# Reordering ScalarE's tile loop, row statistics and sync-queue traffic in a fused attention and mixture-of-experts kernel

**Profiler page.** The page is one execution under the profiler, slowest core; times in us unless marked ns, Lnnn a source line. Parts: engine busy times, 40 slices in busy tenths (PEclk is TensorE's granted clock), DMA queues, the critical chain, the costliest instruction groups (busy, mean ns, idle before and its releaser), DMA issues.

```text
span 1020.5 us, 22864 instructions
## 1 busy us (share of the span) xinstructions
PE 940.0 (92%) x8250; PEld 619.0 (61%) x8250; DVE 585.0 (57%) x1071; ACT 520.7 (51%) x931; POOL 485.2 (48%) x413
## 2 busy tenths in 40 slices
PE   4979999999999768999979999999999999999994
PEld 3435555555556445666757776767666666767672
DVE  5879898989877765775545543333333333333332
ACT  4667888888888765634434532323232332323230
POOL 6467777777776553257845103323232323323232
PEclk9989999999999998999989999999999999999998
DMA  9688998899986446479998657667666666666653
GB/s 318 194 237 226 278 284 198 260 271 295 267 248 167 124 135 197 156 259 349 373 380 268 232 127 108 105 106 100 114 97 107 102 100 107 104 107 103 110 77 50
DMA packets 233008, 189.85 MB, mean 186 GB/s; under 512 B 169795, under 2 KB 170310, under 8 KB 232774
## 3 DMA queue, kind: packets, MB, share of 16 engines
q1 hardware_dynamic: 213424, 144.56, 51.2%
q0 software_dynamic: 17792, 42.74, 22.0%
q10 hardware_dynamic: 1686, 1.09, 0.4%
HBM read 61.30 MB, written 91.40 MB: 150 GB/s over the span
## 4 chain that ended last, share of the span: by engine, by line
PE 64%; DVE 12%; ACT 9%; DMA 8%; issue 3%; POOL 2%; SPq 1%; DVEq 0%; ACTq 0%; POOLq 0%
PE psum L457 56%; DMA arena<-in_ffn_w 4%; ACT arena L768 3%; PE psum L449 3%; PE psum L1441 2%; PE psum L1599 1%; DMA arena<-in_wqT 1%; DVE arena L1180 1%; ACT arena L790 1%; DMA out<-arena 1%; PE psum L1444 1%; DVE small L1183 1%; DVE arena L1371 1%; ACT arena L648 1%; DVE psum L1193 1%
## 5 line engine op out<-in xcount | busy, mean ns | idle before, releaser
L457 PE MATMUL psum<-arena 128*128 128x256 f16 (+3 forms) x5496 | 764.8, 300 | 20.0 <-ACT arena L740 11.0
L457 PEld LDWEIGHTS psum<-arena 128*128 128x128 f16 (+1 forms) x5496 | 473.2, 98 | 281.9 <-issue 15.9
L1013 POOL DMA_INDIRECT out<-arena x78 | 121.0, 1551 | 323.5 <-DVE arena L1427 323.2
L862 ACT ACTIVATE arena<-arena 128x512 f32 x78 | 56.2, 722 | 172.0 <-DVE arena L1427 172.0
L1409 DVE CAST arena<-arena 128x512 f16<-128x512 f32 x78 | 33.3, 427 | 163.2 <-ACT arena L847 163.2
L847 ACT ACTIVATE arena<-psum,small 128x256 f32<-128x256 f32 x156 | 65.4, 470 | 114.3 <-PE psum L457 114.3
L1427 DVE SCALAR_TENSOR_TENSOR arena<-psum,arena 128x512 f32<-128x512 f32 x78 | 58.6, 751 | 95.6 <-PE psum L457 93.8
L449 PE MATMUL psum<-small,arena 128*128 128x128 f16 x1104 | 78.2, 219 | 5.4 <-POOL arena L881 2.3
L886 POOL TENSOR_TENSOR arena<-arena 128x1024 f16<-128x1024 f32 x32 | 68.0, 2126 | 25.9 <-ACT arena L667 25.9
L992 POOL DMA_INDIRECT sorted_rows<-arena x64 | 66.0, 1031 | 18.6 <-issue 9.7
L449 PEld LDWEIGHTS psum<-small,arena 128*128 128x128 f16 x1104 | 63.9, 98 | 17.2 <-issue 9.1
(11 more groups left out here) (156 smaller groups left out, 985.5 us busy)
## 6 DMA issues: line engine op xcount, KB each, us to landing
sorted_rows<-arena SPq DMA_DIRECT2D x26, 804.0 KB, 5.3
arena<-in_ffn_w SPq DMA_DIRECT2D x72, 256.0 KB, 4.1
xrows<-arena SPq DMA_DIRECT2D x32, 512.0 KB, 3.0
arena<-in_x SPq DMA_DIRECT2D x56, 256.0 KB, 4.3
arena<-xrows SPq DMA_DIRECT2D x32, 256.0 KB, 6.2
out<-arena SPq DMA_DIRECT2D x32, 256.0 KB, 5.2
x_parts<-arena SPq DMA_DIRECT2D x24, 256.0 KB, 3.3
arena<-xrows POOLq DMA_DIRECT2D x18, 256.0 KB, 6.5
```

The lines of the kernel that those rows point to most:

```text
L457: last = eng.matmul(dst, lhs(a, k), rhs(c, k), start=(n == 0), stop=(n == 3 * KB - 1))
L862: act.activation(wbias[:, u, :], downb[:, bass.ds(place, 1), :].rearrange("p o n -> p (o n)"), ACT.Copy, scale=slot_meta[:, n % NMETA, u, ...
L1013: pool.indirect_dma_start(out=out[:, :], out_offset=bass.IndirectOffsetOnAxis(ap=slot_meta[:, n % NMETA, u, 0:1].bitcast(U32), axis=0), in ...
```

**Timings so far.**

| what | value |
|---|---|
| time, median of 3 | 1022.38 us (1021.37 to 1025.39) |
| profiled execution: its time / its span | 1022.18 us / 1020.5 us |
| busy of the span | PE 92%, DVE 57%, ACT 51%, POOL 48% |
| 200 to 250 us (attention loop), busy of 50 us | PE 47.44, DVE 44.79, ACT 42.94, POOL 38.05; DMA share 1.01 |
| 420 to 440 us (shared expert), busy of 20 us | PE 19.16; DMA share 0.60 |
| 460 to 540 us, DMA share | 0.99, 0.99, 1.03, 0.88 in four stretches of 20 us |
| 600 to 1020 us (slots), busy of 420 us | PE 406.68 |

**Computes.**

```python
# x (4, 1024, 512), context (4, 64, 512); 16 heads of 32; 8 experts, top 2
def attn(n, ctx):                       # n = layernorm(x)
    q, k, v = heads(n @ Wq.T + bq), heads(ctx @ Wk.T + bk), heads(ctx @ Wv.T + bv)
    s = (einsum('bhqd,bhkd->bhqk', q, k) * tau + delta) / sqrt(32)
    return merge(softmax(s) @ v) @ Wo.T + bo
def ffn(n):                             # n = layernorm(x)
    shared = silu(n @ sh_up_w + sh_up_b) @ sh_down_w + sh_down_b
    w, i = top_k(softmax(n @ gate_w.T), 2); w = w / w.sum()
    comb = one_hot(i) weighted by w
    h = silu(einsum('nd,edh->neh', n, up_w) + up_b)
    return einsum('ned,ne->nd', einsum('neh,ehd->ned', h, down_w) + down_b, comb) + shared
x = x + attn(layernorm(x), ctx)
x = x + ffn(layernorm(x))
```

**Change tried.** ScalarE's loop: the weight parts and the first-norm guess come ahead of q's output, and the output copy right behind it. VectorE takes the moments of an x tile one tile ahead of its normalisation. The sync queue sends 4 fills instead of 8 ahead of the loop, the store of x tile 8 ahead of what follows it, and places the values batch by batch. In the last six tiles (n > 25) the probabilities are transposed, copied and multiplied in a high and a low half. The front row buffers grow from 8 to 12; the four new ones lie in the last expert's weight area. GpSimd splits the weights ahead of q and n. Some semaphores are merged.

```diff
-RING, FRONT = 6, 8
+RING, FRONT = 6, 12
-        FIRST_FILLS, SECOND_FILLS = 8, 11
+        FIRST_FILLS, SECOND_FILLS = 4, 12
...
# sync queue, ahead of the loop
-                for f in range(FIRST_FILLS // 2):
+                for f in range(FIRST_FILLS):
                     fill(f)
                 sp.wait_ge(ln1_done, TB + 1)
                 sp.dma_start(xin[:, 0, :], x[TB + 2]).then_inc(xin_loaded[0], 16)
                 place_values(0)
-                for f in range(FIRST_FILLS // 2, FIRST_FILLS):
-                    fill(f)
+                sp.wait_ge(xlo_done, TB + 1)
+                store_x(sp, TB)
                 sp.wait_ge(ln1_done, TB + 2)
                 sp.dma_start(xin[:, 1, :], x[TB + 3]).then_inc(xin_loaded[1], 16)
-                for m in range(TB, TB + 2):
-                    sp.wait_ge(xlo_done, m + 1)
-                    store_x(sp, m)
+                sp.wait_ge(xlo_done, TB + 2)
+                store_x(sp, TB + 1)
...
# sync queue, in the loop
-                    if m < TILES:
+                    if 1 <= n and m < TILES:
                         sp.wait_ge(xlo_done, m + 1)
                         store_x(sp, m)
...
+                    if n == 0:
+                        sp.wait_ge(ln1_done, m + 1)
+                        sp.dma_start(xin[:, m % 2, :], x[m + 2]).then_inc(xin_loaded[m % 2], 16)
+                        sp.wait_ge(xlo_done, m + 1)
+                        store_x(sp, m)
...
-                    if n == 1:
-                        place_values(1)
-                    if 2 <= n < 2 + FILLS - FIRST_FILLS:
-                        fill(FIRST_FILLS + n - 2)
+                    if 1 <= n < B:
+                        place_values(n)
+                    if 1 <= n < 1 + FILLS - FIRST_FILLS:
+                        fill(FIRST_FILLS + n - 1)
...
# ScalarE, a tile of the loop
-                    act.activation(pT, probT_ps, ACT.Copy).then_inc(pT_ready, 1)
+                    if n <= LAST_Q:
+                        act.activation(pT, probT_ps, ACT.Copy).then_inc(pT_ready, 1)
+                    else:
+                        act.activation(pT[:, HI], probT_ps[:, HI], ACT.Copy).then_inc(pT_ready, 1)
+                        act.wait_ge(pturn_lo, n - LAST_Q)
+                        act.activation(pT[:, LO], probT_ps[:, LO], ACT.Copy).then_inc(pT_lo_ready, 1)
...
+                    if n == 1:
+                        x_hi(TB + 2)
+                        x_hi(TB + 3)
+                    if n >= 1 and m < TILES:
+                        guess_1(m % 2, m - TB)
+                    weight_parts(n)
                     if q < TILES:
                         q_out(q, 4 * (q // KB) - 4)
+                    act.wait_ge(oturn_done, n + 1)
+                    act.activation(oT, turn16_ps, ACT.Copy).then_inc(oT_ready, 1)
                     if 1 <= n <= LAST_Q:
                         n_hi(n - 1)
+                    if n > LAST_Q:
+                        guess_2(n)
                     if n == 0:
-                        x_hi(TB + 2)
-                    if m < TILES:
                         guess_1(m % 2, m - TB)
-                    if n > LAST_Q:
-                        weight_parts(n)
-                    act.wait_ge(oturn_done, n + 1)
-                    act.activation(oT, turn16_ps, ACT.Copy).then_inc(oT_ready, 1)
-                    if n <= LAST_Q:
-                        weight_parts(n)
-                    else:
-                        guess_2(n)
-                    if m < TILES:
+                    elif m < TILES:
                         x_hi(m)
...
# VectorE, a tile of the loop
+                    m = TB + n + 3
                     if n == 0:
-                        split_values(1)
-                        norm(TB + 2)
-                    m = TB + n + 3
-                    if m < TILES:
+                        norm(m - 1)
                         moments(m)
                     if m < TILES:
                         norm(m)
+                    if m + 1 < TILES:
+                        moments(m + 1)
+                    if n == 1:
+                        split_values(1)
...
# TensorE, attention of a tile with n > LAST_Q
+                        for r in range(PAIRS):
+                            for i in (HI, LO):
+                                pe.matmul(att_ps[:, r, 0:VW], pT[:, HI, r, :], vblk[:, i, n // TB, r, :],
+                                          start=(i == HI and r % 4 == 0), stop=False, skip_group_check=True)
+                        pe.wait_ge(pT_lo_ready, n - LAST_Q)
+                        for r in range(PAIRS):
+                            mm = pe.matmul(att_ps[:, r, 0:VW], pT[:, LO, r, :], vblk[:, HI, n // TB, r, :],
+                                           start=False, stop=(r % 4 == 3), skip_group_check=True)
```

More of the change, by code:

```diff
@@ L193, in build_program @@
         NX1, NMETA = 3, 4
-        front_rows = arena[:, FFN0:FFN0 + FRONT * RBUF].rearrange("p (i n) -> p i n", i=FRONT)
+        FRONT_1 = 8
+        FRONT_2 = FRONT - FRONT_1
+        front_rows = arena[:, FFN0:FFN0 + FRONT_1 * RBUF].rearrange("p (i n) -> p i n", i=FRONT_1)
+        more_rows = arena[:, FFN0 - FRONT_2 * RBUF:FFN0].rearrange("p (i n) -> p i n", i=FRONT_2)
         downb = ffn(PLACES * D).rearrange("p (e n) -> p e n", e=PLACES)
-        assert FRONT * RBUF <= PLACES * D
+        assert FRONT_1 * RBUF <= PLACES * D
         RING0 = cuts["ffn"]
@@ L211, in row_buf @@
         def row_buf(n):
-            return front_rows[:, n, :] if n < FRONT else ring_rows[:, (n - FRONT) % RING, :]
+            if n < FRONT_1:
+                return front_rows[:, n, :]
+            return more_rows[:, n - FRONT_1, :] if n < FRONT else ring_rows[:, (n - FRONT) % RING, :]
         def parts(row):
@@ L262, in build_program @@
         slot_sum = rt(SLOTS, 1)
-        assert cuts["rt"] <= FFN0
+        assert cuts["rt"] <= FFN0 - FRONT_2 * RBUF
         psum = ctx.enter_context(nc.psum_tensor("psum", [P, 8, 512], F32))
@@ L304, in build_program @@
             sem("first_stats"), sem("first_mv"), sem("first_log"), sem("first_guess"), sem("first_steps"))
-        trash_zeroed, filled = sem("trash_zeroed"), sem("filled")
+        zeroed = sem("zeroed")
         xin_loaded = s2("xin_loaded")
@@ L320, in build_program @@
             sem("pturn_done"), sem("pT_ready"), sem("att_done"), sem("head_steps"))
+        pturn_lo, pT_lo_ready = sem("pturn_lo"), sem("pT_lo_ready")
         olo_done, oturn_done, oT_ready, proj_done = (
@@ L330, in build_program @@
         wst_hi, wst_split = sem("wst_hi"), sem("wst_split")
-        consts2, iotas_ready, picked, prefix_done, exp_inputs, exps_done, routed, slots_placed = (
-            sem("consts2"), sem("iotas_ready"), sem("picked"), sem("prefix_done"), sem("exp_inputs"),
+        consts2, picked, prefix_done, exp_inputs, exps_done, routed, slots_placed = (
+            sem("consts2"), sem("picked"), sem("prefix_done"), sem("exp_inputs"),
             sem("exps_done"), sem("routed"), sem("slots_placed"))
@@ L412, in load_pair @@
         def load_pair(eng, n):
-            bufs = front_rows[:, n:n + 2, 0:D] if n < FRONT else ring_rows[:, n - FRONT:n - FRONT + 2, 0:D]
+            if n < FRONT_1:
+                bufs = front_rows[:, n:n + 2, 0:D]
+            elif n < FRONT:
+                bufs = more_rows[:, n - FRONT_1:n - FRONT_1 + 2, 0:D]
+            else:
+                bufs = ring_rows[:, n - FRONT:n - FRONT + 2, 0:D]
             eng.dma_start(bufs, xrows[n:n + 2, :, D:XROW].rearrange("t p n -> p t n")).then_inc(pair_loaded[n // 2], 16)
@@ L490, in fill @@
                     sp.dma_start(sorted_rows[s * SB:(s + FILL) * SB, :].rearrange("(s u p) c -> p u s c", u=2, p=P)[:, u],
-                                 zero_row.unsqueeze(1).to_broadcast([P, FILL, ROW])).then_inc(filled, 16)
+                                 zero_row.unsqueeze(1).to_broadcast([P, FILL, ROW])).then_inc(zeroed, 16)
                 sp.wait_ge(consts_ready, 5)
@@ L499, in _, with place_values @@
                         sp.dma_start(kblk[r, h, :, :, j * SK:(j + 1) * SK], k_parts[r, h]).then_inc(kblk_ready, 16)
[L500 to L507, removed]
-                for f in range(FIRST_FILLS // 2):
+                def place_values(b):
+                    sp.wait_ge(v_split, b // 2 + 1)
+                    src = slice(b % 2 * SK, (b % 2 + 1) * SK)
+                    for j in range(2):
+                        r, c = slice(j * SK, (j + 1) * SK), slice(j * DK, (j + 1) * DK)
+                        for h in range(2):
+                            sp.dma_start(vblk[r, h, b, :, c], v_parts[src, h, b // 2, :, c]).then_inc(vblk_ready, 16)
+                for f in range(FIRST_FILLS):
                     fill(f)
@@ L542, in _ @@
                                      ).then_inc(wstage_loaded[(n + 1) % 2], 16)
-                    if m + 2 < TILES:
+                    if n == 0:
[3 more added lines that the diff above has]
+                        store_x(sp, m)
```

(73 more changed lines are left out.)

**Effect.** The kernel now needs 0.71% more time.

| | before | after |
|---|---|---|
| time, median of 9 | 1022.34 us (1021.23 to 1025.95) | 1031.12 us (1024.31 to 1035.67) |
| ratio, 95% interval | | 1.0071 (1.0045 to 1.0096) |
| profiled execution: time / span | 1022.18 / 1020.5 us | 1024.31 / 1022.6 us |

The change makes the kernel 0.7% slower. The profiled execution is the fastest of the nine; a second profile of the same kernel, of an execution of 1032.93 us, is read further down.

What follows compares the result with a forecast made beforehand. The prediction took TensorE's own work to bound the attention tiles once both loops shorten, and TensorE to bound the unchanged expert stage. It summed 1022.4 - 8.9 - 6 - 3 = 1004.5 us, range 997 to 1012.

Steps and rivals of the forecast that it cites:

- TensorE's own pace of 9.94 us: Attention loop: with both loops shorter, TensorE's own work limits at 9.94 us a tile, not 10.41: 8.9 us over nineteen tiles.
- The gap on ScalarE and the wait for the guess: Attention loop: weight parts and a guess fill ScalarE's 1.29 us gap; guess a tile ahead ends VectorE's 0.60 us idle.
- The first tile: Start of attention loop: store goes ahead of fills, x_hi a tile later, against ScalarE's 5.42 us stand; counted 6 us.
- The last six tiles: End of attention loop: TensorE starts on the high half, cutting its 2.50 us wait; 0.5 us a tile, 3 us.
- The front buffers: Twelve front buffers move loads to where transfers are less dense and may pack scatters closer; counted as nothing.
- The other side: Busy transfer engines can't follow faster tiles; closer scatters starve shared expert's weight loads some 20 us: 1028 us; slower 0.02.

**Why the prediction was wrong.**

It said 1004.5 us; the kernel takes 1031.1 us, 0.7% slower than before.

**The main cause.** VectorE wants x tiles earlier than they are there, and everything behind it in its in-order program waits. It stood 15.2 us for x loads between 45 and 300 us, against 1.2 us before, with ScalarE's exponentials and TensorE's output projection behind it. The change does this in two ways. It takes the moments of an x tile one tile earlier, but the kernel holds only two x buffers, and the sync queue issues the load in the same tile in which it is now wanted. And it makes the parts (the high and low f16 halves) of x tiles 10 and 11 a tile later, in tile 1 of the loop, which holds the sync queue, so that the load of x tile 13 is issued at 83.94 us instead of 77.14 us; VectorE waited for that load alone 7.39 us.

With a third x buffer, and the loads issued one tile further ahead, the waits were gone and the kernel took 1019.7 us. With two buffers, but the parts of tiles 10 and 11 made in tile 0 again, the waits fell to 6.7 us and the kernel took 1022.0 us. So the two are of about one size. (The change also puts value placements into the sync queue ahead of some of these loads, 2.75 us of its time ahead of one that VectorE waited for; no run moved them, so their share is open.) With both repairs it took 1014.3 us beside 1024.0 us for the kernel before (ratio 0.9873), 17 us less than as changed. In the old kernel the early moments alone cost 18 us (1041.8 us); 5 us of that are a slower steady tile, as its old order brings the guess too late, and the first four tiles lost 11.6 us.

The Trainium skill, "DMA: Bandwidth & Descriptors", Rules for kernel authors, advises to issue a transfer early and wait on its semaphore late. Here the wait moved up without its issue, and the trace agrees with the advice: 3.9 us lay between the issue at 83.94 us and the moments at 87.80 us, which VectorE could have begun at 80.41 us.

**The steps that failed.** The forecast has the kernel 14.9 us ahead at the end of tile 20 (6 us from the first tile, 8.9 us from the tiles after it). In the profile of its fastest run it was 9.2 us behind there, and 8.8 us in a second profile, so about 24 us of the miss of 26.6 us are made by then. Two steps failed: that tiles 1 to 20 fall to TensorE's own pace of 9.94 us, and that work moved between tiles costs nothing where it goes, a term that the sum doesn't have.

**The gap on ScalarE and the wait for the guess.** The prediction put the weight parts into ScalarE's 1.29 us gap and removed VectorE's 0.60 us idle time. Both waits went. What failed is the next step, that the tile then falls to TensorE's 9.94 us: an undisturbed tile takes 10.13 us, set by VectorE and not by TensorE. VectorE shows no idle time in it, and its second normalisation (line 1229) takes 1.11 us at the median against 0.55 us before. The change brought a GpSimd instruction, the low part of the weights, to the same moment; that this is why it takes longer is read from the traces and shown by no run. Tiles 1 to 20 were forecast 8.9 us shorter. From tile 5 to 20 the profile of the fastest run has 155.57 us against 156.18 us, a gain of 0.6 us: 10.13 us a tile would have given 4.2 us (156.18 - 15 x 10.13), and the rest went in longer tiles, four of them (10, 11, 16 and 20) with a wait of VectorE on an x load.

**The first tile.** The prediction had a store of x parts go ahead of fills and the next x parts made a tile later. Its size was right: 6.3 us gained at the end of tile 0 against 6 forecast. But the second half of the mechanism was not needed for it: with the parts made in tile 0 again, behind the output copy, tile 0 ended just as early (62.83 us against 62.80 us). And its price was put at nothing. The parts moved out of tile 0 had to be made in tile 1, and tile 2 then took 22.44 us instead of 10.31 us; with them back in tile 0 it took 12.20 us. The prediction saw that the load of the next x tile would end last, and asked only what that meant for tile 0.

**The last six tiles.** Here TensorE was to start on the high half of the probabilities. Its wait of 2.50 us fell to 1.65 + 0.26 us and a tile from 9.78 to 9.36 us, 0.42 us against 0.5 us forecast. In the profile of the fastest run the whole loop end (tile 25 to 31) gained 4.65 us, in that of a median run it lost 1.4 us (59.82 against 58.41 us), since two of its tiles ran in part at 1.2 GHz. The kernel before has one such tile in its profile too, of 11.04 us (granted clock 0.83 between 360 and 370 us). Between the two profiles of the changed kernel this makes 5.6 us; whether it makes the spread of 11 us between its runs, which the prediction hadn't counted, is not shown, as the other runs have no profile. TensorE stands 1.65 us in these tiles in both profiles; why the clock fell in one and not in the other stays open.

**The front buffers.** Nothing was counted, and nothing is seen: from tile 31 to the end the kernel took 632.4 us before and 630.4 and 633.3 us in two profiles after.

**The other side.** The prediction named transfer engines that cannot follow, and starved weight loads in the shared expert. Its price of 1028 us doesn't come out of its terms: with the 8.9 us lost and 20 us more it is 1033.4 us (1022.4 - 6 - 3 + 20). Neither came: most of the loss was made by tile 5, with the third buffer the same traffic ran at 9.94 to 10.13 us a tile from tile 7 on, and the shared expert lost nothing that shows. The time near 1028 us is another mechanism's. The kernel was slower by a wait that the prediction had not asked about: when the data that an instruction needs is issued, once the instruction stands a tile earlier. With both repairs, 1014.3 us is still 10 us over the forecast: tiles 2 and 6, at 13.48 and 13.91 us, are 7.5 us of it over 9.94, and the eleven tiles from 10 to 20, at 10.13 us, are 11 x 0.19 = 2.1 us. TensorE waited 2.36 us in tile 6 for a transposed x from the sync queue, and 2.41 us in tile 2 behind the split of the last values on VectorE (0.89 + 1.53 us), which the change moved there from tile 0; no run moved it back.

**What to carry to other kernels.**

When an instruction is moved a step earlier in an in-order engine, move the issue of its data too, and add the buffer that this needs; else the transfer's latency lands on everything behind it on that engine. Follow a part that is moved out of a tile into the tile where it goes, with what the in-order DMA queue waits for there. And a gap closed on two engines gives the pace of the third only if the new order doesn't bring two engines into each other's way.

**What the runs showed of the hardware.**

VectorE's normalisation of 128x512 f32 took 0.55 us at each of 22 tiles before, with GpSimd idle at its start, and 1.10 to 1.12 us at 17 of 20 tiles after, with GpSimd's subtraction (two inputs in SBUF, 1.16 us) under way. Each slow one ends 0.27 to 0.29 us after the GpSimd instruction: GpSimd's ran from 205.00 to 206.16 us, VectorE's from 205.32 to 206.44 us. When it started 0.27 us ahead of GpSimd's end (at 108.19 us) it took 0.56 us, and 0.93 us when 0.65 us ahead (at 173.71 us). In the run with both repairs the tiles at 9.94 us are those where it took 0.56 to 0.97 us, and the tiles at 10.13 us those at 1.11 to 1.13 us. No run moved that instruction alone, so this is read from the traces. The Trainium skill, "SBUF — State Buffer", Who interferes with whom, says that VectorE, in a mode that uses both its ports, and GpSimd share one port pair under an exclusive lock, so that the later instruction is blocked for the whole of the other, and it counts this kind of VectorE instruction (tensor_scalar) among those that can enter such a mode. The trace agrees as to who yields: the earlier GpSimd instruction kept its 1.16 us. A whole 0.55 us behind GpSimd's end is not seen; 0.28 us is.

Two executions of one program agreed to 0.5 us up to tile 26 and stood 5.6 us apart five tiles later; the difference sits in two tiles, of 12.54 and 12.22 us instead of 9.36 us, in which the granted clock was 0.66 over 10 us instead of 1.00. One profile, and the fastest run's at that, understated the loss: +2.1 us in its span, +8.8 us in the medians.
